# Queries and keys copied to the scores' layout in two column halves, all copies issued by SyncE

## Chip, cores and metric

The kernel runs on the 8 cores of one Trainium2 chip, one image of the batch on each core, with no exchange between cores. The metric is device microseconds (us) of the slowest core. Before the change three runs gave 999.95, 1002.03 and 1001.86 us, a median of 1001.86 us.

## What is computed

An image of 56 x 56 positions with 64 channels is a sequence of 3,136 tokens. The reference runs a similarity stage, a Conformer-like block and a mixture of experts over it. The change lies between the projection of queries and keys and the attention scores of the middle block:

```python
h = _ln(x, a_ng, a_nb)
qkv = (h @ qkv_w.T + qkv_b).reshape(B, T, 3, H, hd)        # T = 3136, H = 4, hd = 16
...
scores = jnp.einsum('bhqd,bhkd->bhqk', q, k) * hd ** (-0.5)
...
bias = rel_bias[idx].transpose(2, 0, 1)                    # relative position, from sines and cosines
attn = jax.nn.softmax(scores + bias[None], axis=-1)
o = jnp.einsum('bhqk,bhkd->bhqd', attn, v)
```

## The kernel before

The program is a chain of blocks. In a block each engine has an instruction stream of its own, and streams wait for each other by semaphores. At a block's end all five engines (TensorE, VectorE, ScalarE, GpSimd, SyncE) meet at a barrier: none begins the next block before the last has issued everything of this one. A DMA counts as issued when the engine has handed it over; that its data has landed is a matter of a semaphore of its own.

**The block of the projection (lines 733 to 883).** TensorE projects queries and keys into a packed layout, 7 column chunks of 448 tokens (`NQC`, `QC`), in each chunk a matmul for the queries and one for the keys (line 750), 14 in all. Of each, ScalarE writes a high half in f16 (line 817, `qk_hi`; the tensors are `Z2` and `G`, called `Q4` and `K4` in this block) and an f32 copy (line 821, `qk_copied`), and GpSimd subtracts the two into the low half in f16 (line 872, `low_ready`; the tensor `XHL`, called `LO4`). In the packed layout head h holds partitions 32h to 32h + 31. The score matmul wants another layout, in `QB` (queries) and `KB` (keys): for each head three groups of 32 rows beneath each other, high, high and low for the queries against high, low and high for the keys. The helper `scatter` (line 857) copies one group: 4 DMAs, one per head, each of 32 rows with all 3,136 columns, 196 KB. There are 6 groups, so 24 DMAs: 4 groups from the high halves, issued by SyncE after all 14 high halves (line 882), and 2 from the low halves, issued by GpSimd after its last subtraction (line 876).

Beside this, TensorE and VectorE find the maxima of the first 192 queries (lines 683, 688 and 695), TensorE projects the values (line 758), and at the end the maxima go through VectorE (lines 703 to 709), TensorE (lines 717, 721) and ScalarE (line 728, four copies into two further rows of `QB`).

**The block of attention (lines 886 to 1026).** TensorE first waits for all 24 copies (`high_landed`, `low_landed`) and then goes through 7 query chunks, the first of 192 queries, each over 25 key tiles of 128 keys. For a tile there are 4 score matmuls, one per head (line 940), 4 exponentials on ScalarE (line 977), 4 matmuls with the values (line 912), and steps that find the maxima of the next chunk: two matmuls on TensorE (line 683) and one reduction over 896 columns on VectorE (line 695). Two pairs of banks hold the steps, so the third step needs the first reduction. The order on TensorE is written by hand: `"01aV2bc3"`, scores of heads 0 and 1, steps, values, scores of head 2, steps, scores of head 3. VectorE first does `dve_lone_heads` (lines 979 to 987: six memsets and two multiplications), which nothing uses before chunk 2, and then the reductions. ScalarE's first instruction is a table load (line 1005) of the set that its functions since line 808 (copy, logarithm, exponential) already use.

Of the kernel before, what the change touches and what calls it, by code (L numbers as in the profile page):

```python
# [26 lines left out]
HEADS, HD = 4, 16  # L27
QC = 448
NQC = T // QC
# [15 lines left out]
SCORE_ROWS = 32  # L45
# [24 lines left out]
LN_EXP = "natural_log_exp_and_others"  # L70
# [6 lines left out]
def build(nc, x, tables, trig, iota, sel, params, dw, w_conv, w_f1u, w_f1d, w_f2u, w_f2d,  # L77
          wqk, wv, wo, w_pw1, w_pw2, w_gate, b_gate, w_e1, w_e2, w_e3, out):
    with ExitStack() as ctx:
        def sb(name, shape, dt=F32):  # L80
            return ctx.enter_context(nc.sbuf_tensor(name, shape, dt))
# [35 lines left out]
        QB = sb("QB", [128, HEADS, T], F16)  # L117
        KB = sb("KB", [128, HEADS, T], F16)
# [33 lines left out]
        Q4, K4 = HI4  # L152
        F4 = prf[:, 0:4 * QC].rearrange("p (a n) -> p a n", a=4)
        LO4 = [XHL[:, part, :] for part in range(2)]
# [17 lines left out]
        def isem(name):  # L172
            return sem(name)
# [14 lines left out]
        feat_ready, qk_ready, qk_hi, qk_copied, low_ready, v_ready, v_copied, v_zeroed = [  # L188
            isem(n) for n in ("feat_ready", "qk_ready", "qk_hi", "qk_copied", "low_ready", "v_ready", "v_copied", "v_zeroed")]
        qm_zeroed, qm_ready, lone_set, qp_ready = isem("qm_zeroed"), isem("qm_ready"), isem("lone_set"), isem("qp_ready")  # L190
        high_landed, low_landed = isem("high_landed"), isem("low_landed")
# [52 lines left out]
        with nc.Block() as block:  # L244
# [8 lines left out]
            @block.sync  # L253
            def _(sp):
                for s, n in CREDITS:
                    sp.sem_inc(s, n)
                load_image(sp)
                for dst, src in loads:
                    sp.dma_start(dst, src).then_inc(weights_loaded, 16)
# [378 lines left out]
        def full_tiles(m):  # L638
            return AWIDTHS[m] // ATILE

        def half_tile(m):
            return AWIDTHS[m] % ATILE > 0

        def steps_per_kc(m):
            return HEADS // 2 * full_tiles(m) + half_tile(m)
# [16 lines left out]
        def pe_max_step(pe, m, p):  # L662
            g = steps_before(m) + p
            kc, n = divmod(p, steps_per_kc(m))
            keys, bank = slice(QC * kc, QC * (kc + 1)), 3 + 2 * (g % 2)

            if m == 2 and p == 0:
                pe.wait_ge(qp_ready, 2)
            pe.wait_ge(max_read[g % 2], g // 2 + 1)

            def operands(h, queries):
                if m == 1:
                    return QB[0:MROW, h, queries], KB[0:MROW, h, keys]
                if m:
                    rows = slice(2 * SCORE_ROWS * (h // 2), 2 * SCORE_ROWS * (h // 2 + 1))
                    return QP[rows, h % 2, queries], K4[rows, keys]
                return QM[:, h, queries], K4[:, keys]

            if n < HEADS // 2 * full_tiles(m):
                t, pair = divmod(n, 2)  # L680
                for e in range(2):
                    q, k = operands(heads_of(m, pair)[e], slice(AT0[m] + ATILE * t, AT0[m] + ATILE * (t + 1)))
                    mm = pe.matmul(ps[:, bank + e, 0:QC], q, k, start=True, stop=True)  # L683
            else:
                for h in range(HEADS):
                    half = slice(HTILE * (h % 2), HTILE * (h % 2 + 1))
                    q, k = operands(h, slice(AT0[m + 1] - HTILE, AT0[m + 1]))
                    mm = pe.matmul(ps[half, bank + h // 2, 0:QC], q, k, start=True, stop=True)
            mm.then_inc(max_ready, 1)
# [41 lines left out]
        with nc.Block() as block:  # L731
# [3 lines left out]
            VALUES_AFTER = [10, 12, 14, 16, 18, 20, 20]  # L735
            assert QKBANK[0] != VBANK[(VGROUPS - 1) % 2]
            PER_KC = steps_per_kc(0)
            assert AWIDTHS[0] <= QC

            @block.tensor  # L740
            def _(pe):
# [11 lines left out]
                def project_values(g):  # L753

                    if g >= 2:
                        pe.wait_ge(v_copied, g - 1)
                    for j in range(4 * g, min(4 * g + 4, KT)):
                        mm = pe.matmul(ps[:, VBANK[g % 2], 128 * (j % 4):128 * (j % 4) + 128], hS[:, key0(j):key0(j) + 128], wv_sb[:, :], start=True, stop=True)
                    mm.then_inc(v_ready, 1)
# [15 lines left out]
                for kc in range(NQC):  # L775

                    pe.wait_ge(qk_hi, 2 * (kc + 1))
                    for n in range(PER_KC):
                        pe_max_step(pe, 0, PER_KC * kc + n)
                        if n < 2 and 2 * kc + n + 2 < NQC:  # L780
                            project(2 * kc + n + 2)
                        for g, step in enumerate(VALUES_AFTER):
                            if step == PER_KC * kc + n:
                                project_values(g)
# [70 lines left out]
                    dve_max_step(dve, 0, p)  # L855
                dve_max_of_chunk(dve, 0)

            def scatter(queue, dst, k, src, landed):

                for h in range(HEADS):  # L860
                    queue.dma_start(dst[SCORE_ROWS * k:SCORE_ROWS * (k + 1), h, :],
                                    src[SCORE_ROWS * h:SCORE_ROWS * (h + 1), :]).then_inc(landed, 16)

            @block.gpsimd
            def _(pool):
                pool.memset(QM[:, :, :], 0.0).then_inc(qm_zeroed, 1)
                pool.memset(V[0:KDUP, KT - 1, :], 0.0).then_inc(v_zeroed, 1)
                for u in range(2 * NQC):
                    cols = slice(QC * (u // 2), QC * (u // 2 + 1))
                    pool.wait_ge(qk_hi, u + 1)  # L870
                    pool.wait_ge(qk_copied, u + 1)
                    pool.tensor_tensor(LO4[u % 2][:, cols], F4[:, u % 4, :], HI4[u % 2][:, cols], ALU.subtract).then_inc(low_ready, 1)

                pool.wait_ge(low_ready, 2 * NQC)
                for dst, k, src in ((KB, 1, LO4[1]), (QB, 2, LO4[0])):
                    scatter(pool, dst, k, src, low_landed)

            @block.sync
            def _(sp):

                sp.wait_ge(qk_hi, 2 * NQC)
                for dst, k, src in ((QB, 0, Q4), (KB, 0, K4), (QB, 1, Q4), (KB, 2, K4)):
                    scatter(sp, dst, k, src, high_landed)


        with nc.Block() as block:  # L886
# [18 lines left out]
            def pe_values(pe, i, k):  # L905
                w = AWIDTHS[i]
                if k == 0:

                    pe.wait_ge(o_copied, i + 1)
                pe.wait_ge(exp_ready, i * NEXP + (EXP_SLOTS + HEADS * (k + 1)))  # L910
                for h in range(HEADS):
                    mm = pe.matmul(ps[32 * h:32 * h + 32, 7, 0:w], V[:, k, 32 * h:32 * h + 32], PR[:, k % PV_SLOTS, h, 0:w],  # L912
                                   start=(k == 0), stop=(k == KT - 1))
                mm.then_inc(o_part, 1)
# [36 lines left out]
            def pe_chunk(pe, i):  # L951
                for j in range(KT):
                    for what in ORDER[i]:
                        if what in "0123":
                            pe_scores(pe, i, j, int(what))
                        elif what in PARTS:
                            m, steps = steps_at(i, j, PARTS.index(what))
                            for p in steps:
                                pe_max_step(pe, m, p)
                        elif j >= LAG:  # L960
                            pe_values(pe, i, j - LAG)
                        elif i:
                            pe_values(pe, i - 1, KT + j - LAG)
                    if i < LAST and j == KT - 2:
                        pe.wait_ge(exp_ready, i * NEXP + (ROWS_N + 1))
                        pe_max_rows(pe, i + 1, ROWS_N % EXP_SLOTS)
# [26 lines left out]
            @block.tensor  # L993
            def _(pe):

                pe.wait_ge(high_landed, 16 * 4 * HEADS)
                pe.wait_ge(low_landed, 16 * 2 * HEADS)
                for i in range(NAC):
                    pe_chunk(pe, i)
                for k in range(KT - LAG, KT):  # L1000
                    pe_values(pe, LAST, k)

            @block.scalar
            def _(act):
                act.preload_act_table_set(LN_EXP)
                for i in range(NAC):
                    act_chunk(act, i)

# [626 lines left out]
```

## Time and profile before

| | before |
|---|---|
| runs, us | 999.95, 1002.03, 1001.86 (median 1001.86) |
| the profiled execution, us | 999.86 |
| its span on the slowest core (core 6) | 997.8 |
| spans of the eight cores | 990.9 to 997.8 |
| TensorE busy | 920.4 us (92%) |
| VectorE busy | 682.5 us (68%) |
| ScalarE busy | 662.5 us (66%) |
| GpSimd busy | 141.6 us (14%) |

The span runs from the first to the last instruction of a core; the profiled execution took 2.1 us more than the longest span. TensorE is busy in nearly all of the 40 slices of the span; busy shares are an average over stages with different limits, so a place in the program has to be read by itself.

### The profile page before, as it was taken

To read this page: it belongs to the slowest core of one execution; us is meant where nothing else is said; L and a number is where in the kernel's file an instruction comes from. 1 tells how busy PE (TensorE), PEld (TensorE's weight loads), DVE (VectorE), ACT (ScalarE), POOL (GpSimd) and SP (SyncE) were. 2 spreads that over 40 slices of the span, in tenths; PEclk is the share of its full clock that TensorE was granted. 3 is DMA by queue.
4 is the path that set the end of the run, shared out by engine and by line. 5 is a ranking of instruction groups with operands and counts; after the bars stand their busy time and mean duration, and the time that the engine had idled before them with its cause. 6 is when DMAs were issued, how large, how long until landed. Compare 5 with 4: busy or idle time off the path is not lost. (4 is left out here: it accounts for less than half of the span.)

```text
span 997.8 us, 15314 instructions; the slowest of 8 cores (990.9 to 997.8 us)
## 1 busy us (share of the span) xinstructions
PE 920.4 (92%) x5892; PEld 325.8 (33%) x5892; DVE 682.5 (68%) x959; ACT 662.5 (66%) x1287; POOL 141.6 (14%) x128
## 2 busy tenths in 40 slices
PE   4989999899598999999999999999998998899998
PEld 3433333444333222222222222222244444333333
DVE  3667777337699898887887888840038526877775
ACT  3645565875356668777778787789974476555564
POOL 0599000007000000000000000000020001234443
PEclk9999999998699899999999999999999998999999
DMA  8000000002600000000000000000000000000000
GB/s 202 2 1 1 1 1 1 0 1 60 134 1 1 1 2 1 1 1 1 1 1 1 1 1 1 2 1 1 1 1 1 2 0 1 1 11 6 6 6 10
DMA packets 10376, 11.64 MB, mean 12 GB/s; under 512 B 7904, under 2 KB 8736, under 8 KB 10144
## 3 DMA queue, kind: packets, MB, share of 16 engines
q1 hardware_dynamic: 9632, 8.41, 3.8%
q0 software_dynamic: 384, 1.61, 0.7%
q8 instruction: 46, 0.75, 0.3%
q10 hardware_dynamic: 288, 0.66, 0.2%
q14 instruction: 26, 0.21, 0.1%
HBM read 5.05 MB, written 0.80 MB: 6 GB/s over the span
## 5 line engine op out<-in xcount | busy, mean ns | idle before, releaser
L977 ACT ACTIVATE PR<-ps 128x512 f32<-128x512 f32 (+2 forms) x700 | 337.5, 545 | 108.3 <-PE ps L940 104.9
L695 DVE TENSOR_REDUCE pmx<-ps 128x2 f32<-128x896 f32 x343 | 357.4, 1088 | 62.6 <-PE ps L683 57.5
L940 PE MATMUL ps<-QB,KB 98*128 98x512 f16 (+2 forms) x700 | 196.8, 364 | 17.9 <-DMA KB<-G 8.4
L912 PE MATMUL ps<-PR,V 128*32 128x512 f32 (+2 forms) x1400 | 168.8, 556 | 0.0
L940 PEld LDWEIGHTS ps<-QB,KB 98*128 98x128 f16 x700 | 56.6, 98 | 223.2 <-ACT PR L977 158.9
L441 DVE TENSOR_TENSOR PR<-PR 128x784 f32<-128x784 f32 x100 | 99.6, 1039 | 39.1 <-ACT PR L531 39.1
L531 ACT ACTIVATE PR<-ps 128x784 f32<-128x784 f32 x100 | 76.8, 821 | 60.7 <-PE ps L405 60.7
L683 PE MATMUL ps<-G,hall 64*128 64x448 f16 x560 | 91.7, 363 | 9.9 <-DVE pmx L695 9.6
L1184 ACT ACTIVATE PR<-ps 128x448 f32<-128x448 f32 x112 | 61.0, 546 | 50.7 <-PE ps L1134 49.8
L1215 DVE TENSOR_TENSOR PR<-PR,ps 128x448 f32<-128x448 f32 x112 | 69.3, 621 | 34.3 <-ACT PR L1184 34.3
L424 PE MATMUL ps<-PR,V 128*64 128x392 f32 x400 | 80.2, 521 | 3.8 <-DVE PR L441 3.7
L1496 POOL TENSOR_SCALAR X<-X,par 128x392 f32<-128x392 f32 x4 | 5.1, 1286 | 476.3 <-POOLq L886 476.3
L1134 PE MATMUL ps<-XHL,e_hi 64*128 64x448 f16 x448 | 72.3, 356 | 0.0
L1228 POOL TENSOR_TENSOR PR<-PR 128x448 f32<-128x448 f32 x48 | 54.6, 1137 | 104.3 <-DVE PR L1204 104.3
L405 PE MATMUL ps<-XHL 64*128 64x392 f16 x600 | 58.8, 330 | 0.9 <-PEq L244 0.9
L1054 PE MATMUL ps<-PR,e 128*64 128x448 f32 x224 | 55.2, 571 | 4.8 <-DVE PR L1204 4.8
L1134 PE MATMUL ps<-XHL,e_lo 64*128 64x448 f16 x224 | 49.9, 353 | 0.0
L991 DVE COPY XHL<-ps 128x512 f32<-128x512 f32 (+2 forms) x7 | 4.4, 622 | 59.8 <-PE ps L912 59.8
L912 PEld LDWEIGHTS ps<-PR,V 128*32 128x32 f32 x1400 | 27.9, 108 | 48.1 <-issue 27.5
L683 PEld LDWEIGHTS ps<-G,hall 64*128 64x128 f16 x560 | 22.1, 94 | 64.8 <-issue 36.4
L405 PEld LDWEIGHTS ps<-XHL 64*128 64x128 f16 x600 | 25.4, 95 | 45.7 <-ACT PR L531 27.8
L424 PEld LDWEIGHTS ps<-PR,V 128*64 128x64 f32 x400 | 24.4, 139 | 40.8 <-DVE PR L441 21.5
(214 smaller groups left out, 914.0 us busy)
## 6 DMA issues: line engine op xcount, KB each, us to landing
QB<-Z SPq DMA_DIRECT2D x8, 196.0 KB, 5.3
KB<-G SPq DMA_DIRECT2D x8, 196.0 KB, 7.4
KB<-in_w_e SPq DMA_DIRECT2D x2, 512.0 KB, 8.5
xt<-in_x SPq DMA_DIRECT2D x2, 392.0 KB, 6.6
KB<-XHL POOLq DMA_DIRECT2D x4, 196.0 KB, 6.6
QB<-XHL POOLq DMA_DIRECT2D x4, 196.0 KB, 8.9
out<-V SPq DMA_DIRECT2D x7, 112.0 KB, 2.0
tab<-in_tables ACTq DMA_DIRECT2D x1, 576.0 KB, 4.2
```

The costliest lines, as they stand in the source:

```text
L405: mm = pe.matmul(ps[:, 2 * s + h, 0:CH], XHL[rows, key_part, key0(j):key0(j) + 128], XHL[rows, part, ds(i * CH + HALF * h, CH)], start=(t ...
L424: mm = pe.matmul(ps[64 * h:64 * h + 64, 6 + i % 2, 0:CH], T0[:, k, :], SM[:, n % NSM, CH * h:CH * (h + 1)], start=(k == 0), stop=(k == KT ...
L441: dve.tensor_tensor(SM[:, n % NSM, :], r, r, ALU.mult).then_inc(simsq_ready, 1)
L531: act.activation(RL[:, n % RELU_SLOTS, :].rearrange("p (h n) -> p h n", h=2), ps[:, 2 * s:2 * s + 2, 0:CH], ACT.Relu).then_inc(relu_ready, 1)
L683: mm = pe.matmul(ps[:, bank + e, 0:QC], q, k, start=True, stop=True)
L695: dve.tensor_reduce(pmx[:, 2 * n:2 * n + 2, kc:kc + 1], ps[:, 3 + 2 * (g % 2):5 + 2 * (g % 2), 0:QC], AX.X, ALU.max).then_inc(max_read[g % ...
L912: mm = pe.matmul(ps[32 * h:32 * h + 32, 7, 0:w], V[:, k, 32 * h:32 * h + 32], PR[:, k % PV_SLOTS, h, 0:w], start=(k == 0), stop=(k == KT - 1))
L940: pe.matmul(ps[:, score_bank(i, n), 0:AWIDTHS[i]], KB[0:MROW + 2, h, key0(j):key0(j) + 128], QB[0:MROW + 2, h, chunk(i)], start=True, stop ...
L977: act.activation(PR[:, j % PV_SLOTS, h, 0:AWIDTHS[i]], ps[:, score_bank(i, n), 0:AWIDTHS[i]], ACT.Exp).then_inc(exp_ready, 1)
L1134: mm = pe.matmul(ps[:, 2 * s + k, 0:QC], w[rows, e, :], XHL[rows, part, ds(i * QC, QC)], start=(n == 0), stop=(n == len(terms) - 1))
L1184: act.activation(SL[:, e % NH, :], ps[:, 2 * hidden_slot(i, e), 0:QC], ACT.Silu).then_inc(gsilu_ready, 1)
L1215: dve.tensor_tensor(HB[:, e % NH, :], SL[:, e % NH, :], ps[:, 2 * hidden_slot(i, e) + 1, 0:QC], ALU.mult).then_inc(hid_ready, 1)
```

## The change

Line numbers of the changed kernel are shifted by up to 3 against those of the kernel before. The table of column halves is new: chunks 0 to 3 (1,792 columns) and chunks 4 to 6 (1,344 columns). SyncE goes through it; for each half it waits for the high halves of that part, issues 16 DMAs, waits for the low halves and issues 8. GpSimd issues none. The table load at the start of attention is taken out.

```diff
+            SCATTERED = [(0, 4), (4, NQC)]
...
-            def scatter(queue, dst, k, src, landed):
+            def scatter(queue, dst, k, src, cols, landed):
 
                 for h in range(HEADS):
-                    queue.dma_start(dst[SCORE_ROWS * k:SCORE_ROWS * (k + 1), h, :],
-                                    src[SCORE_ROWS * h:SCORE_ROWS * (h + 1), :]).then_inc(landed, 16)
+                    queue.dma_start(dst[SCORE_ROWS * k:SCORE_ROWS * (k + 1), h, cols],
+                                    src[SCORE_ROWS * h:SCORE_ROWS * (h + 1), cols]).then_inc(landed, 16)
...
-                pool.wait_ge(low_ready, 2 * NQC)
-                for dst, k, src in ((KB, 1, LO4[1]), (QB, 2, LO4[0])):
-                    scatter(pool, dst, k, src, low_landed)
-
             @block.sync
             def _(sp):
-
-                sp.wait_ge(qk_hi, 2 * NQC)
-                for dst, k, src in ((QB, 0, Q4), (KB, 0, K4), (QB, 1, Q4), (KB, 2, K4)):
-                    scatter(sp, dst, k, src, high_landed)
+                for first, end in SCATTERED:
+                    cols = slice(QC * first, QC * end)
+                    sp.wait_ge(qk_hi, 2 * end)
+                    for dst, k, src in ((QB, 0, Q4), (KB, 0, K4), (QB, 1, Q4), (KB, 2, K4)):
+                        scatter(sp, dst, k, src, cols, high_landed)
+                    sp.wait_ge(low_ready, 2 * end)
+                    for dst, k, src in ((KB, 1, LO4[1]), (QB, 2, LO4[0])):
+                        scatter(sp, dst, k, src, cols, low_landed)
...
-                pe.wait_ge(high_landed, 16 * 4 * HEADS)
-                pe.wait_ge(low_landed, 16 * 2 * HEADS)
+                pe.wait_ge(high_landed, 16 * 4 * HEADS * len(SCATTERED))
+                pe.wait_ge(low_landed, 16 * 2 * HEADS * len(SCATTERED))
...
             def _(act):
-                act.preload_act_table_set(LN_EXP)
                 for i in range(NAC):
                     act_chunk(act, i)
```

SyncE's stream in the block of the projection, before the change, from the barrier at its start (L878) to the branch at its end (L731); `Z`, `G` and `XHL` are the queries' high halves, the keys' high halves and the low halves:

```order
L878 UNCONDITIONAL_BRANCH
L861 DMA QB<-Z 32x3136 x4
L861 DMA KB<-G 32x3136 x4
L861 DMA QB<-Z 32x3136 x4
L861 DMA KB<-G 32x3136 x4
L731 UNCONDITIONAL_BRANCH
```

and with the change, the rows of DMAs that stand between the same two:

```order
L862 DMA QB<-Z 32x1792 x4
L862 DMA KB<-G 32x1792 x4
L862 DMA QB<-Z 32x1792 x4
L862 DMA KB<-G 32x1792 x4
L862 DMA KB<-XHL 32x1792 x4
L862 DMA QB<-XHL 32x1792 x4
L862 DMA QB<-Z 32x1344 x4
L862 DMA KB<-G 32x1344 x4
L862 DMA QB<-Z 32x1344 x4
L862 DMA KB<-G 32x1344 x4
L862 DMA KB<-XHL 32x1344 x4
L862 DMA QB<-XHL 32x1344 x4
```

SyncE issued 16 DMAs of 3,136 columns; it now issues 24 of 1,792 and then 24 of 1,344, 48 in all, the low halves' among them, and only then comes to the barrier.

ScalarE's stream at the border of the two blocks, before the change, from its last work in the projection's block to the first exponentials of attention:

```order
L728 ACTIVATE QB<-ps 2x192 x4
L731 UNCONDITIONAL_BRANCH
L1003 UNCONDITIONAL_BRANCH
L1005 ACT_TABLE_LOAD
L977 ACTIVATE PR<-ps 128x192 x96
```

and with the change:

```order
L728 ACTIVATE QB<-ps 2x192 x4
L731 UNCONDITIONAL_BRANCH
L1004 UNCONDITIONAL_BRANCH
L978 ACTIVATE PR<-ps 128x192 x96
L728 ACTIVATE QB<-ps 2x384 x4
```

The table load is gone and no other has come in its place.

## Rows read from the trace of the kernel before

**Rows 1.** Spans and granted TensorE clock, the slowest core
```profile
core 6: 997.8 us, clock 0.972
```
**Rows 2.** Waits of TensorE from 255 to 270 us, in total, times, longest
```profile
PE ps L940 <- DMA KB<-G: 8.4, 1, 8.4
```
**Rows 3.** Timeline at the blocks' border: start us, us, engine, line, what [idle before <-releaser]
```profile
258.06 1.35 ACT L728 ACTIVATE QB<-ps 2x192 f16<-2x192 f32 x4 [1.72 <-PE ps L721]
260.41 1.28 ACT L1005 ACT_TABLE_LOAD   x1 [1.00 <-PEq L731]
260.48 0.06 DVE L981 MEMSET lone<- 128x1 f32 x1 [3.82 <-PEq L731]
...
261.41 1.98 DVE L987 TENSOR_SCALAR hall<-Z,lone 128x3136 f16<-128x3136 f16 x2
...
266.43 0.66 PE L940 MATMUL ps<-QB,KB 98*128 98x192 f16 x3 [8.41 <-DMA KB<-G]
...
266.87 0.78 ACT L977 ACTIVATE PR<-ps 128x192 f32<-128x192 f32 x3 [5.18 <-PE ps L940]
...
267.88 2.09 DVE L695 TENSOR_REDUCE pmx<-ps 128x2 f32<-128x896 f32 x2 [4.49 <-PE ps L683]
```
**Rows 4.** Timeline of SyncE's queue, DMAs one by one: the first four, the last four
```profile
241.57 0.56 SPq L861 DMA_DIRECT2D QB<-Z  x1
242.18 0.59 SPq L861 DMA_DIRECT2D QB<-Z  x1
242.82 0.59 SPq L861 DMA_DIRECT2D QB<-Z  x1
243.45 0.66 SPq L861 DMA_DIRECT2D QB<-Z  x1
...
256.57 0.59 SPq L861 DMA_DIRECT2D KB<-G  x1
257.20 0.59 SPq L861 DMA_DIRECT2D KB<-G  x1
257.84 1.28 SPq L861 DMA_DIRECT2D KB<-G  x1
259.17 0.59 SPq L861 DMA_DIRECT2D KB<-G  x1
```
**Rows 5.** Issues from 241.56 to 241.59 us: count, KB each, us to landing
```profile
QB<-Z SPq DMA_DIRECT2D x1, 196.0 KB, 2.7
```
**Rows 6.** Windows: length, PE PEld DVE ACT POOL busy, PEclk, DMA share, GB/s
```profile
242.60:264.40 21.80, 13.04 (x90) 8.48 (x88) 16.08 (x25) 6.42 (x12) 4.76 (x9) 0.87 1.01 220
...
258.00:260.00 2.00, 0.02 (x1) 0.00 (x0) 0.00 (x0) 1.28 (x4) 0.00 (x0) 0.63 0.99 198
260.00:262.00 2.00, 0.00 (x0) 0.00 (x0) 0.94 (x7) 1.28 (x1) 0.00 (x0) 0.50 1.02 220
...
273.00:276.00 3.00, 3.00 (x19) 1.24 (x17) 2.04 (x3) 1.10 (x4) 0.00 (x0) 0.57 0.00 0
276.00:279.00 3.00, 2.56 (x28) 1.04 (x26) 3.00 (x4) 1.52 (x6) 0.00 (x0) 1.00 0.00 0
```
**Rows 7.** Timeline: high halves 8 and 14, low half 8, GpSimd's DMAs
```profile
233.69 0.54 ACT L817 ACTIVATE G<-ps 128x448 f16<-128x448 f32 x1
...
240.99 0.55 ACT L817 ACTIVATE G<-ps 128x448 f16<-128x448 f32 x1
...
234.85 1.03 POOL L872 TENSOR_TENSOR XHL<-PR,G 128x448 f16<-128x448 f32 x1
...
243.58 2.18 POOL L861 DMA_DIRECT2D KB<-XHL  x4 [0.31 <-POOL XHL L872]
```
**Rows 8.** Timeline of VectorE from 270 us, the reductions of attention
```profile
270.30 2.09 DVE L695 TENSOR_REDUCE pmx<-ps 128x2 f32<-128x896 f32 x2 [0.33 <-PE ps L683]
272.71 2.09 DVE L695 TENSOR_REDUCE pmx<-ps 128x2 f32<-128x896 f32 x2 [0.33 <-PE ps L683]
275.76 10.13 DVE L695 TENSOR_REDUCE pmx<-ps 128x2 f32<-128x896 f32 x10 [0.96 <-PE ps L683]
```
**Rows 9.** DMA issues of other lines: duration ns min/median/max; us to landing
```profile
L259 SPq DMA_DIRECT2D e<-in_w_e x1: 432/432/432, 16.2 to 16.2; - x1
...
out<-V SPq DMA_DIRECT2D x7, 112.0 KB, 2.0
```

## Prediction, made before the change was run

> **What bounds the kernel now.** Begin with the spans: the slowest core took 997.8 us [rows 1], and the profiled execution 999.86 us, 2.0 us less than the median of the runs (1001.86). All sums below are made against that execution on that core and then carried to the median. The change touches only the border between projection and attention, so the next view is who waits there. TensorE waits once, 8.4 us, for the copies into `KB` [rows 2]. That is the whole prize of any edit here: 0.84% of the time.
>
> The timeline shows what ends the wait [rows 3]. ScalarE's last copy ends at 258.06 + 1.35 = 259.41. VectorE starts the next block at 260.48, TensorE at 266.43. SyncE's last issue ends at 259.17 + 0.59 = 259.76 [rows 4], so the block's end is set by SyncE, 0.35 us after ScalarE, and the barrier costs 0.72 us (259.76 to 260.48). TensorE then waits 6 us more: the last DMA lands 266.43 - 259.17 = 7.26 us after its issue began. The very first one, alone in the queue, needed 2.7 us [rows 5]. The difference is queueing. The windows say on what: from 242.6 to 264.4 the DMA engines are busy to 1.01 and move 220 GB/s [rows 6]. The copies are now bound by data, 21.8 us of it, beginning one microsecond after the last high half.
>
> **Part 1: an earlier start.** The old gate was high half 14, ready at 240.99 + 0.55 = 241.54; SyncE followed 0.03 us later [rows 7, 4]. The new gate is high half 8, ready at 233.69 + 0.54 = 234.23 [rows 7]. SyncE starts at 234.26, 7.31 us earlier. Low half 8 is ready at 234.85 + 1.03 = 235.88 and the last ones before 243.58, where GpSimd's DMAs used to begin [rows 7]; by the pitch below SyncE comes to them at 244.3 and later, so none of the new waits is felt, and nobody is queued behind SyncE but its own DMAs.
>
> **Part 2: 48 issues on one queue.** SyncE had 16, GpSimd 8; the halves double them and the move puts all on SyncE. The price of an issue that nothing stalls: the first starts are 0.61, 0.64 and 0.63 us apart, and 256.57 to 257.84 gives 0.635 [rows 4]. I take 0.63; these are DMAs of the same form, 32 rows from one part of the on-chip memory to another, only with longer rows. The bounds are 0.61 (the smallest distance) and 0.70 (the fourth, 0.66 us and the gap of 0.04, when GpSimd had begun to issue too). The 48th issue starts at 234.26 + 47 x 0.63 = 263.87 and ends at 264.46, against 259.76: the barrier comes **4.7 us later**. Nothing covers this: ScalarE is done at 259.4 and VectorE earlier.
>
> **Part 3: the data.** At 220 GB/s a DMA of 196 KB needs 0.91 us, one of 112 KB 0.52 and one of 84 KB 0.39. The old ones took longer than an issue, so the queue filled; the new ones take less than 0.63, so it should stay empty and each DMA lands as if alone. That is 2.7 us less the smaller data, 2.7 - 0.91 + 0.39 = 2.2 for the last. Bounds: 2.0, the median of seven 112 KB stores at the program's end [rows 9], and 2.7. The tail of 7.26 us becomes 2.2, **5.1 us shorter**. TensorE restarts at 263.87 + 2.2 = 266.07, against 266.43: -0.36 us. The bound has passed from data to issue, and the early start is spent on the 32 further issues.
>
> **Part 4: VectorE behind the barrier.** Its work on lone heads lasted from 260.48 to 261.41 + 1.98 = 263.39, 2.91 us, hidden under TensorE's wait. Now it starts at 264.46 + 0.72 = 265.18 and ends at 268.09. The first maxima are there 1.45 us after the restart (266.43 to 267.88 [rows 3]), at 267.52. So the first reduction begins at 268.09, against 267.88: +0.21 us. In these first tiles VectorE works 2.09 us of each 2.41 and idles 0.33 [rows 8], so one tile gives that back. Were the slack gone, the cost would be the full 0.21.
>
> **Part 5: the table load.** 1.28 us on ScalarE from 260.41, with its next work at 266.87 [rows 3]: worth nothing now, hidden under the copies. It would stay hidden even behind the later barrier, ending near 266.4 with the first exponential due at 266.07 + 0.44 = 266.5. Between 0 and 1.28 I take 0.
>
> **Part 6: GpSimd** loses 8 issues of about 0.55 us each (2.18 / 4 [rows 7]); it reached the barrier long before SyncE, so 0.
>
> **Clock.** TensorE's granted clock falls right after it goes idle (mean 0.63 from 258 to 260, then 0.50, that is 1.2 GHz) and is back at 2.4 GHz near 275.6 (0.57 then 1.00 [rows 6]), some 9 us after the restart. At the lower level two reductions' worth of steps take 2.41 us, at the full one VectorE is the bound, 10 in 10.13 us [rows 8]. The idle time begins in the same place and ends within a microsecond of the old one, so I count 0; 3 us more at the lower level would cost about 3 x 0.38 / 2.41 = 0.5.
>
> **Sum.** Between -0.36 (TensorE's restart) and +0.21 (VectorE's first reduction), say -0.1: 999.76 for the profiled execution, 1001.8 against the median. A measurement of this kernel can tell about 0.2%, 2.0 us, from no change: I forecast **no difference**.
>
> **A rule weighed.** The trace has 0.59 us for an issue beside 0.52 and 0.39 us of data per new DMA: issuing is the dearer of the two. The Trainium skill (DMA: Bandwidth & Descriptors, "Issuing engines are not separate DMA queues") says that issuing from several engines saves only the sequencer's time, "which is usually small relative to the DMA itself". By that rule the move to SyncE is free, issue hides under data, and the time would be that of the first rival. For 196 KB the two were 0.59 against 0.91, so the row speaks against applying it to the halves.
>
> **Rival A, faster: issues are cheap.** Loads from main memory were issued in 0.43 us [rows 9], with the gap 0.48. Then the 48th issue starts at 256.8 and lands at 259.0; the data, 21.8 us from about 1.0 us after 234.26, ends near 257.1, in agreement. The barrier is then ScalarE's, 259.41 + 0.72 = 260.1: TensorE restarts 6.3 us earlier, VectorE's first reduction comes at 263.04, 4.8 us earlier. About -5: **996.9**. For it: that row, and the early start is real. Against: all unstalled copies of this form took 0.56 to 0.59, with rows of the same number.
>
> **Rival B, slower: the queue still stalls.** SyncE's issues stall today while many DMAs have not landed, even when GpSimd's are through (1.28 us for the last but one [rows 4]). If the limit is a number of DMAs and not of bytes, 48 meet it more often than 16. From 256.57 to 259.76 four took 0.80 each. With 0.80 the 48th starts at 271.86, TensorE restarts at 274.06 (+7.6), VectorE's first reduction comes at 271.86 + 0.59 + 0.72 + 2.91 = 276.08 (+8.2): about +8, **1009.8**. It decides from a pitch of (266.43 + 2.0 - 2.2 - 234.26) / 47 = 0.68 on. Against it: the DMAs of halves leave the queue faster than they come.
>
> **Rival C: the change does less than it says**, a load comes back or DMAs stay whole. The instruction streams show 24 DMAs of each half and no load before the exponentials; with no chance of its own.
>
> **Numbers.** Forecast (pitch 0.61 to 0.68): 0.72. A: 0.11. B, pitch over 0.68: 0.17. The forecast's own range is 47 x 0.02 + 0.36 = 1.3 us below to 2.0 above, and the runs scatter 1.9 below and 0.2 above their median. The range goes from 998.0 (1001.86 - 1.3 - 1.9, and a little into A) to 1006.5 (pitch 0.73, about half of B); left out are half of each rival and some scatter, 0.18. Scatter moves 0.04 of the forecast's chance over the 2.0 us: faster 0.12, same 0.68, slower 0.20.
>
> **What would show it.** Right: 48 issues with starts 0.63 us apart from about 7.3 us before the last high half; DMA share well under 1; SyncE's last issue ending some 5 us after ScalarE's last copy; the last landing 2.2 us after its issue; TensorE's wait still near 8 us; VectorE's first reduction led by its own lone heads. Wrong: starts 0.5 us apart with TensorE back 2 us after its last matmul (A), or issues of over 1 us among the 48 (B), or landings that grow along the queue.

## The result, and the profile after

The changed kernel is slightly slower. 20 runs have a median of 1003.88 us, 20 runs of the kernel before one of 1001.86 us; the ratio is 1.0020, with a 95% interval of 1.0010 to 1.0029. That is 2.0 us, just at the bound of 0.2% beyond which I had called it slower. The forecast was 1001.8 us, no difference. The time lies in the range, but the direction is real and was not forecast.

The spans of the eight cores in the profiled execution (1004.35 us), to be read beside [rows 1]:

```profile
core 0: 1000.4 us, clock 0.968
core 1: 1002.2 us, clock 0.966
core 2: 997.4 us, clock 0.973
core 3: 998.8 us, clock 0.970
core 4: 996.2 us, clock 0.974
core 5: 994.2 us, clock 0.976
core 6: 994.8 us, clock 0.977
core 7: 999.5 us, clock 0.968
```

Cores differ by 8 us in one execution of either kernel, so a single core's span says little about 2 us. Two things say more: places measured from a fixed point on each core, and means over the cores of all runs. The mean span over the cores is 997.8 us with the change (18 runs) and 995.7 us for the kernel before (19 runs, those timed beside the first four experiments below, since only their spans are kept); with standard errors of 0.2 and 0.3 the difference is again 2 us. (Disturbed runs are left out of means and ratios.)

The timeline of SyncE's queue on core 6, in fours, answers to [rows 4]:

```profile
232.11 2.46 SPq L862 DMA_DIRECT2D QB<-Z  x4
234.62 2.50 SPq L862 DMA_DIRECT2D KB<-G  x4
237.17 2.50 SPq L862 DMA_DIRECT2D QB<-Z  x4
239.72 2.50 SPq L862 DMA_DIRECT2D KB<-G  x4
242.25 2.50 SPq L862 DMA_DIRECT2D KB<-XHL  x4
244.79 2.49 SPq L862 DMA_DIRECT2D QB<-XHL  x4
247.33 2.50 SPq L862 DMA_DIRECT2D QB<-Z  x4
249.87 4.05 SPq L862 DMA_DIRECT2D KB<-G  x4
253.96 2.82 SPq L862 DMA_DIRECT2D QB<-Z  x4
256.83 2.48 SPq L862 DMA_DIRECT2D KB<-G  x4
259.36 2.49 SPq L862 DMA_DIRECT2D KB<-XHL  x4
261.89 2.49 SPq L862 DMA_DIRECT2D QB<-XHL  x4
```

There are 48 issues, back to back. Ten of the twelve fours take 2.5 us: a pitch of 0.63 us, whether a DMA has 112 or 84 KB. Two do not, with 4.05 and 2.82. One by one, the first lines are the stalled one and its neighbours, and the last two the pause at the second place:

```profile
249.87 0.59 SPq L862 DMA_DIRECT2D KB<-G  x1
250.51 2.14 SPq L862 DMA_DIRECT2D KB<-G  x1
252.69 0.59 SPq L862 DMA_DIRECT2D KB<-G  x1
...
254.60 0.59 SPq L862 DMA_DIRECT2D QB<-Z  x1
255.64 0.51 SPq L862 DMA_DIRECT2D QB<-Z  x1
```

The issue at 250.51 takes 2.14 us, 1.55 too many. Between 255.19 and 255.64 there is a gap of 0.45 where all others are 0.04. The queues and issues in the window from 250.5 to 252.4 us (packets, MB, share of 16 engines):

```profile
q1 hardware_dynamic: 88, 0.16, 33.7%
q8 instruction: 1, 0.02, 5.6%
...
KB<-G SPq DMA_DIRECT2D x1, 84.0 KB, 3.6
```

The copies use a third of the engines' time, so data is not short. But one large packet of instructions is on the way (q8 is marked so), and it alone takes 5.6% of 16 engines for 1.9 us, which is 1.7 us of one engine. The DMA issued into it lands after 3.6 us and the one ahead of it after 3.7, where others of this size need 2.1. The same kind of packet stands beside a stall in the kernel before: in its window from 257.3 to 258.8 us, beside the 1.28 us issue of [rows 4],

```profile
q1 hardware_dynamic: 70, 0.29, 98.2%
q8 instruction: 1, 0.02, 5.7%
```

The stall goes with the packet and not with a count of DMAs. In the kernel before a long issue overlaps this packet on six of the eight cores (on the other two SyncE is through by then), with the change and in whole_on_sync (below) on all eight; it is the 14th to 16th issue before, the 21st or 22nd in whole_on_sync and the 30th to 32nd with the change. That the packet causes the stall is the reading that fits all of these; no run took the packet away.

The border of the blocks on core 6, to be read beside [rows 3]:

```profile
255.91 1.35 ACT L728 ACTIVATE QB<-ps 2x192 f16<-2x192 f32 x4 [1.72 <-PE ps L721]
...
265.10 0.06 DVE L982 MEMSET lone<- 128x1 f32 x1 [10.59 <-PEq L731]
...
266.00 0.64 PE L941 MATMUL ps<-QB,KB 98*128 98x192 f16 x3 [10.13 <-DMA QB<-XHL]
266.04 1.98 DVE L988 TENSOR_SCALAR hall<-Z,lone 128x3136 f16<-128x3136 f16 x2
...
266.41 0.78 ACT L978 ACTIVATE PR<-ps 128x192 f32<-128x192 f32 x3 [9.15 <-PE ps L941]
...
267.94 4.20 DVE L695 TENSOR_REDUCE pmx<-ps 128x2 f32<-128x896 f32 x4
```

ScalarE is done at 257.26, and TensorE waits 10.1 us, not 8.4. VectorE is kept from the block until 265.10, and its first reduction stands right behind its lone heads. The last DMA lands 2.1 us after its issue, where 2.2 was forecast:

```profile
QB<-XHL SPq DMA_DIRECT2D x1, 84.0 KB, 2.1
```

The cores reach the border at different times, so all kernels below are compared by distances in us from the end of the last high half, each the median of eight cores of a profile. Before, SyncE's last issue ends 18.0 after it, the first score matmul begins at 24.9, VectorE's first reduction at 26.3. With the change it is 23.9, 25.6 and 27.4. ScalarE's last copy ends at 17.9 in both.

### The profile page after: what moved, and what is told of

The parts are those of the page before. It is cut to its first block and busy times, and to the rows that moved or that the text cites. A ratio compares the mean times of both kernels' runs of the same rounds, so it can differ in the third digit from the quotient of the medians.

```text
span 1002.2 us, 15337 instructions; the slowest of 8 cores (994.2 to 1002.2 us)
## 1 busy us (share of the span) xinstructions
PE 924.5 (92%) x5892; PEld 328.8 (33%) x5892; DVE 682.5 (68%) x959; ACT 661.6 (66%) x1286; POOL 137.5 (14%) x120
## 5 line engine op out<-in xcount | busy, mean ns | idle before, releaser
L913 PEld LDWEIGHTS ps<-PR,V 128*32 128x32 f32 x1400 | 28.0, 109 | 48.4 <-issue 27.7
L405 PEld LDWEIGHTS ps<-XHL 64*128 64x128 f16 x600 | 25.4, 94 | 45.8 <-ACT PR L531 27.8
L424 PEld LDWEIGHTS ps<-PR,V 128*64 128x64 f32 x400 | 24.4, 139 | 40.8 <-DVE PR L441 21.5
```

Of the source, the lines that this page charges most:

```text
L405: mm = pe.matmul(ps[:, 2 * s + h, 0:CH], XHL[rows, key_part, key0(j):key0(j) + 128], XHL[rows, part, ds(i * CH + HALF * h, CH)], start=(t ...
L424: mm = pe.matmul(ps[64 * h:64 * h + 64, 6 + i % 2, 0:CH], T0[:, k, :], SM[:, n % NSM, CH * h:CH * (h + 1)], start=(k == 0), stop=(k == KT ...
```

## Experiments

Every ratio is to the kernel before, timed beside it. The three middle columns are the distances just defined.

| kernel | last issue ends | first score | first reduction | ratio (95% interval) |
|---|---|---|---|---|
| before | 18.0 | 24.9 | 26.3 | 1 |
| the change | 23.9 | 25.6 | 27.4 | 1.0020 (1.0010 to 1.0029) |
| load_back | 24.3 | 25.9 | 27.8 | 1.0021 (1.0010 to 1.0032) |
| whole_on_sync | 18.1 | 25.4 | 26.8 | 1.0026 (1.0011 to 1.0041) |
| three_parts | 36.4 | 37.9 | 39.9 | 1.0168 (1.0145 to 1.0191) |
| lone_early | 24.1 | 25.7 | 27.2 | 1.0030 (1.0016 to 1.0044) |
| low_on_gpsimd | 17.8 | 19.4 | 21.3 | 0.9940 (0.9921 to 0.9959) |
| high_halves_only | 18.0 | 19.6 | 21.5 | 0.9945 (0.9926 to 0.9965) |
| low_gpsimd_lone | 18.1 | 19.7 | 21.1 | 0.9957 (0.9941 to 0.9972) |
| gate_plus_04 | 17.8 | 25.1 | 26.6 | 1.0010 (0.9993 to 1.0027) |
| gate_plus_17 | 20.3 | 27.1 | 28.5 | 1.0018 (1.0004 to 1.0032) |
| filler_before | 18.2 | 24.6 | 25.5 | 1.0001 (0.9991 to 1.0010) |
| filler_change | 24.2 | 25.8 | 27.7 | 1.0023 (1.0014 to 1.0032) |
| filler_low_gpsimd | 17.8 | 19.4 | 21.3 | 0.9958 (0.9946 to 0.9970) |

**Low halves back on GpSimd.** Against the changed kernel:

```diff
+                pool.wait_ge(low_ready, 2 * NQC)
+                for dst, k, src in ((KB, 1, LO4[1]), (QB, 2, LO4[0])):
+                    scatter(pool, dst, k, src, slice(0, T), low_landed)
...
-                    sp.wait_ge(low_ready, 2 * end)
-                    for dst, k, src in ((KB, 1, LO4[1]), (QB, 2, LO4[0])):
-                        scatter(sp, dst, k, src, cols, low_landed)
...
-                pe.wait_ge(low_landed, 16 * 2 * HEADS * len(SCATTERED))
+                pe.wait_ge(low_landed, 16 * 2 * HEADS)
```

> GpSimd issues the 8 DMAs of the low halves again, whole and after its last subtraction; SyncE issues the high halves in two column halves, 32 DMAs. My theory (48 issues on one queue at 0.62 to 0.63 us, plus stalls of 1.3 to 2 us, set the restart of TensorE): SyncE is done before ScalarE's last copy, so the barrier is ScalarE's again, and TensorE's first score matmul comes 18.6 to 19.5 us after the last high half, against 24.9 before the change and 26.6 with it; VectorE's first reduction of attention 21.5 us after it, behind its lone heads. Time 0.995 of the kernel before, at most 0.997. Rival (the copies are bound by data or by a queue that fills, whoever issues them): 24 to 25 us and no difference.

It came out so: 19.4, 21.3 and 0.9940. SyncE's queue, one stretch (columns as in [rows 6]) and the border, core 6:

```profile
234.24 2.47 SPq L862 DMA_DIRECT2D QB<-Z  x4
236.75 2.50 SPq L862 DMA_DIRECT2D KB<-G  x4
239.29 2.50 SPq L862 DMA_DIRECT2D QB<-Z  x4
241.83 2.50 SPq L862 DMA_DIRECT2D KB<-G  x4
244.37 4.11 SPq L862 DMA_DIRECT2D QB<-Z  x4
248.53 5.01 SPq L862 DMA_DIRECT2D KB<-G  x4
253.58 3.56 SPq L862 DMA_DIRECT2D QB<-Z  x4
257.18 2.49 SPq L862 DMA_DIRECT2D KB<-G  x4
...
248.00:250.00 2.00, 2.00 (x15) 1.48 (x14) 1.87 (x3) 0.60 (x1) 0.00 (x0) 1.00 1.05 259
...
258.04 1.35 ACT L728 ACTIVATE QB<-ps 2x192 f16<-2x192 f32 x4 [1.72 <-PE ps L721]
...
261.24 0.66 PE L942 MATMUL ps<-QB,KB 98*128 98x192 f16 x3 [3.23 <-DMA KB<-G]
```

The first 16 issues are bound by issue as in the change. From 244.4 on, with GpSimd's DMAs beside them, data binds again (the DMA engines are busy to 1.05) and SyncE stalls. But the last of 32 ends at 259.67, 0.28 us after ScalarE's last copy (259.39), and TensorE's wait is 3.2 us. The early start pays when 16 issues fewer stand on the queue.

**All 24 whole on SyncE.**

```diff
-            SCATTERED = [(0, 4), (4, NQC)]
+            SCATTERED = [(0, NQC)]
```

> All 24 DMAs whole, all on SyncE, after the last high half, no table load. My theory (issues cost 0.63 us, data 0.91 us per DMA, so data hides them): first score matmul 24.5 to 25.5 us after the last high half, time 1.000 of the kernel before, within 0.001. Rival (moving the low halves to SyncE is what costs, not the doubled count): over 26.5 us and 1.002.

The restart is as expected (25.4): moving the low halves without splitting costs half a microsecond there and nothing at the barrier. The ratio is not: 1.0026, of which 0.5 us explain a fifth. I had expected 1.000, and 1.002 was the figure of the rival (moving the low halves to SyncE is what costs), though that rival's restart of over 26.5 did not come. So a shift of the restart is not the whole cost; this is taken up below.

**The table load put back.**

```diff
             def _(act):
+                act.preload_act_table_set(LN_EXP)
                 for i in range(NAC):
                     act_chunk(act, i)
```

> The changed kernel with the table load at the start of attention put back. My theory (the load is hidden): first exponential within 0.1 us of the changed kernel's, time 1.002 of the kernel before, as the changed kernel. Rival (the load would show behind the later barrier): up to 1.3 us more, 1.003.

Its ratio is the change's. Its first exponential is 0.3 us later than there (26.3 against 26.0) and not within the 0.1 I expected, but SyncE's last issue is as much later, and the exponential stands 0.4 us behind the first score matmul in both. The load is free.

**Three parts.**

```diff
-            SCATTERED = [(0, 4), (4, NQC)]
+            SCATTERED = [(0, 3), (3, 5), (5, NQC)]
```

> Three column parts (chunks 0 to 2, 3 and 4, 5 and 6), all on SyncE: 72 DMAs, started after high half 6, some 9.3 us before the last. My theory (issue bound): 71 x 0.63 = 44.7 us, with stalls of about 2 us and 2.1 us to land 39 to 40 us from the last high half to the first score matmul, 13 us more than with the change; time 1.014 to 1.016 of the kernel before. Rival (data bound, the parts only start earlier): 27 us or less and no difference to the change.

72 issues take from -9.4 to 36.4 us, 0.635 each. With the same data, 24 more issues at 0.6 us and a start 2.1 us earlier move the first score matmul by 12.3 us against the change, to 37.9 where I expected 39 to 40. That the copies were bound by issue is shown. The ratio (expected: 1.014 to 1.016) is above its range all the same.

**The wait behind the barrier.** VectorE's lone heads are moved to where it waits:

```diff
                 dve_max_of_chunk(dve, 0)
+                dve.wait_ge(v_ready, VGROUPS)
+                dve_lone_heads(dve)
...
             @block.vector
             def _(dve):
-                dve_lone_heads(dve)
```

> The changed kernel with VectorE's work on lone heads done at the end of the projection's block, where VectorE waits for the barrier anyway. If VectorE behind the barrier costs anything (it began its first reduction 1.8 us after the first score matmul, 1.45 before the change), the reduction comes 1.45 us after the score matmul again, which itself stays at 25.6 us after the last high half: time 1.0015 of the kernel before, 0.0005 less than the change. Rival (hidden in the slack of VectorE): 1.002, as the changed kernel.

> Low halves issued whole by GpSimd, high halves in two column halves by SyncE, and VectorE's lone heads in the projection's block. Restart of TensorE 18.7 to 20.1 us after the last high half as without the last edit; first reduction 1.45 us after it (20.9 at the median core) and not 21.3. Time 0.993 of the kernel before. Rival (lone heads hidden): 0.994, as without it.

In both, VectorE's first reduction comes 1.43 us after the first score matmul again, and neither became faster: 1.0030 and 0.9957, each with an interval that overlaps that of the kernel without the edit. So no cost of the late VectorE is seen, within intervals of some 1.5 us either way, and the slack of part 4 is enough to cover it.

**A pure delay of the copies**, in the kernel before:

```diff
                 sp.wait_ge(qk_hi, 2 * NQC)
+                sp.wait_ge(qk_copied, 2 * NQC)
```

> The kernel before, unchanged but for SyncE's gate: it also waits for the last f32 copy, which ends 0.43 us after the last high half. A pure delay of the copies. Theory (a shift of the restart costs more than itself, because TensorE's granted clock stays at the lower level for longer and falls again later): first score matmul 25.2 to 25.4 us after the last high half (24.9 before), mean granted clock of the stretch from 250 to 300 us lower than before on most cores, as in the run with 24 whole DMAs on SyncE, and time 1.001 to 1.003 of the kernel before. Rival (a delay costs what it is): 1.0004, no difference.

and with `low_ready` in place of `qk_copied`:

> The kernel before, but SyncE also waits for the last low half, 1.73 us after the last high half. Theory of the clock: first score matmul 26.3 to 26.6 us after the last high half, time 1.003 of the kernel before, within 0.001. Rival (a delay costs what it is): 1.0017.

The first moved the restart by 0.3 us, its interval holds both theories, and the granted clock from 250 to 300 us did not fall (0.825 in the mean of the cores, as before). The second moved the restart by 2.2 us, to 27.1 where I expected 26.3 to 26.6, and cost 1.0018, 1.8 us: about what the delay is. Its granted clock from 250 to 300 us was 0.774, as low as with the change (0.778). The test is a weak one: the interval reaches from 0.4 to 3.2 us, and by the mean span of the cores, used below, it cost 2.6 us with a standard error of 0.5. So the theory that a delay costs more than itself is not confirmed, and not refuted either.

**TensorE kept busy while it waits**, with matmuls nobody reads:

```diff
+        def pe_filler(pe, n, bank):
+            for _ in range(n):
+                pe.matmul(ps[:, bank, 0:QC], K4[:, 0:128], Q4[:, 0:QC], start=True, stop=True)
...
+                pe_filler(pe, 6, QKBANK[1])
                 pe_max_rows(pe, 0, QKBANK[0])
+                pe_filler(pe, 8, QKBANK[1])
...
+                pe_filler(pe, 22, 0)
                 pe.wait_ge(high_landed, 16 * 4 * HEADS)
```

> The kernel before with matmuls on TensorE whose result nobody reads, where it waits: 6 ahead of the maxima's turn, 8 behind it, 22 at the start of attention (448 columns of f16, about 0.19 us each at 2.4 GHz, so 4.2 us of the 5.9 us between barrier and restart). Copies and all other work as before. Theory of the clock (a part of each time here is the lower level that follows TensorE's idle stretch): the granted clock from 250 to 300 us rises from 0.83 towards 1.00, the first score matmul stays 24.9 us after the last high half, and 9 us at 2.41 instead of 2.03 us a tile come back: 1.5 us or more, time 0.997 to 0.9985 of the kernel before. Rival (the clock's stretch costs nothing, VectorE being the bound): 1.000. If the clock falls all the same, the fillers run at 0.36 us each and delay the restart by 2 us: 1.002.

> The changed kernel with such matmuls: 6 ahead of the maxima's turn, 36 behind it (6.8 us at 2.4 GHz, of the 7.5 us until the barrier), 2 at the start of attention. Theory of the clock: its excess over the shift of the restart goes, and more: first score matmul still 25.6 us after the last high half, granted clock from 250 to 300 us near 1.00, time 0.9985 to 1.000 of the kernel before. Rival (the change's excess has another cause, such as GpSimd's missing DMAs): 1.002 as the change.

> The low halves issued whole by GpSimd, the high ones in two column halves by SyncE, and such matmuls: 6, 7 and 2. Theory of the clock: restart 19.4 us after the last high half as without them, the clock from 250 to 300 us near 1.00, time 0.991 to 0.993 of the kernel before. Rival: 0.994 to 0.995, as without them.

The fillers raised the mean granted clock over all cores and runs from 0.974 to 0.980, and bought nothing: 1.0001. The other two are no better than without them: 1.0023, which was the rival's figure (another cause, such as GpSimd's missing DMAs), and 0.9958. The windows of core 0 in the first one show what the clock did:

```profile
260.00:265.00 5.00, 4.04 (x23) 1.92 (x21) 2.34 (x8) 1.47 (x2) 0.00 (x0) 1.00 0.99 214
265.00:270.00 5.00, 3.27 (x18) 1.36 (x17) 2.43 (x3) 1.78 (x7) 0.00 (x0) 0.97 0.03 9
270.00:275.00 5.00, 4.90 (x24) 2.09 (x23) 3.84 (x4) 2.20 (x8) 0.00 (x0) 0.50 0.00 0
275.00:280.00 5.00, 5.00 (x30) 2.05 (x28) 3.64 (x4) 1.75 (x7) 0.00 (x0) 0.50 0.02 3
```

Columns: length, busy time of TensorE, its weight loads, VectorE, ScalarE and GpSimd, then clock, DMA share and GB/s. The fillers hold the clock at 2.4 GHz to the restart, but on core 0 it falls some 3 us behind it and stays at 1.2 GHz for 10 us of work (3.4 to 6.8 us on the other cores). In the kernel before it is at 1.2 GHz for 17 us, and nearly half of those are TensorE's wait, where the clock costs nothing. On core 0 the fillers bought back mostly that half. Between first exponential and the end of chunk 0, time at 1.2 GHz went from 10.3 to 7.1 us, and the chunk from 54.0 to 53.4 us (means of eight cores).

**The part that pays, alone.** The kernel before with SyncE's high halves split, and nothing else of the change:

> The kernel before with one part of the change: SyncE's high halves in two column halves (32 DMAs), GpSimd's low halves whole as before, the table load kept. The same as the run with the low halves on GpSimd but for the table load. Theory (48 issues on one queue are what cost): restart 19.4 us after the last high half, first exponential at most 0.3 us later than there since the load of 1.28 us now begins at the barrier, 18.5 us after the last high half, and ends at 19.8; time 0.994 to 0.996 of the kernel before. Rival (the gain measured there was chance or came from the missing load): 0.998 or more.

Restart 19.6, first exponential 0.2 us later than without the load, ratio 0.9945. The gain of low_on_gpsimd is confirmed by a second measurement, and it does not come from the missing load.

## Where the rest of the 2 us is

Seven stretches of the two profiles, as means over the eight cores, in us:

| stretch | before | the change |
|---|---|---|
| start to the last high half | 240.7 | 240.2 |
| to the first exponential | 25.1 | 26.1 |
| attention, chunk 0 | 54.0 | 55.4 |
| chunk 1 | 65.7 | 65.9 |
| chunks 2 to 6 | 334.4 | 334.2 |
| to the experts' block | 122.3 | 122.4 |
| the experts' block | 152.7 | 153.7 |

The border itself takes 1.0 us. Chunk 0 and the experts' block (the mixture of experts at the end) take 1.4 and 1.1 us more, and nothing in them was edited. Both spent more time at 1.2 GHz: 13.8 us against 10.3 in chunk 0, and 7.6 against 3.4 in the experts' block. Core 0 from 266 to 284 us, before and with the change (columns as above), shows it best, where the difference is large:

```profile
266.00:284.00 18.00, 16.64 (x113) 6.73 (x112) 16.43 (x17) 8.83 (x32) 0.00 (x0) 0.80 0.00 1
```

```profile
266.00:284.00 18.00, 17.10 (x85) 6.97 (x85) 14.54 (x18) 7.39 (x27) 0.00 (x0) 0.56 0.00 0
```

TensorE is as busy, and gets through 85 matmuls instead of 113. Over all cores of 13 profiles (104 cores, all but high_halves_only) a stretch lasts longer by 0.26 us for each microsecond at 1.2 GHz in chunk 0 (correlation 0.8), by 0.35 in chunk 1 and by 0.25 in the experts' block (both over 0.9).

These two rows must not be read as the change's own. The 3.4 us of the kernel before in the experts' block is the least of all 14 profiles; gate_plus_04 and high_halves_only have 6.5 and 9.3 us there, and blocks of 153.4 and 154.1 us. And chunk 0, measured from its first exponential to that of chunk 1, takes 52.8 us before and 54.2 with the change, but also 53.7 in low_on_gpsimd and 53.6 in high_halves_only, which are faster kernels.

One profile exaggerates, since its cores were 3.2 us longer in the mean where all runs give 2.0. Over all runs the mean granted clock of the cores is 0.9738 before and 0.9724 with the change, which is 0.0014 / 0.5 of 998 us, 2.8 us more at the lower level. At 0.25 to 0.35 that is 0.7 to 1.0 us, an estimate. With the 1.0 us of the border it makes 1.7 to 2.0 of the 2.0 us measured. It is a soft one: part of the time at the lower level lies in TensorE's wait, where it costs nothing, and the kernel before has a clock of 0.9738 to 0.9745 from one set of runs to the next. For whole_on_sync the same sum is 0.5 us and, at a clock of 0.9701, 1.9 to 2.6 us, so 2.4 to 3.1 against 2.7 measured on the mean of the cores.

This is an account that fits, not a cause that was shown. The experiments made to show it did not: gate_plus_17 cost 1.8 us (2.6 on the mean of the cores) where the account has over 3, and filler_change stayed at 1.0023 with a mean clock of 0.978. Why the lower level lasts longer after a restart half a microsecond or so later stays open.

One rival stands. In all six kernels in which SyncE issues every copy (the change, load_back, whole_on_sync, three_parts, lone_early, filler_change) the time exceeds the shift of the restart, by 1.1 to 3.8 us; in the seven others it departs from the shift by -0.5 to +1.3 us. Each single figure is uncertain by 1 to 2 us. Something in taking the low halves from GpSimd may thus cost a microsecond or more beyond the restart; no run separates this from the clock.

## Why the prediction was wrong

**What bounds the kernel now: right.** Data bound the copies, and TensorE's wait was the prize: with the early start kept and fewer issues on the queue (low_on_gpsimd) it shrank on core 6 from 8.4 to 3.2 us, and the time by 6 us.

**Part 1, the early start: right.** SyncE starts 7.28 us before the end of the last high half on seven cores (7.22 on core 5), and none of its new waits is felt.

**Part 2, the 48 issues: this is the step that was mis-sized.** "I take 0.63" is the pitch of every issue that nothing stalls. But I multiplied by 47 and left no room for a stall. From first start to last end the queue took 31.2 us at the median core (32.3 on core 6), where the prediction has 30.2. On core 6 this is the whole miss of the restart: 24.5 us after the last high half by the prediction, 26.6 in the trace. The row that should have warned me was in the prediction: the 1.28 us issue of [rows 4]. I read it as a full queue and gave it to rival B. It coincides with a packet of instructions on one of the 16 engines, and such a packet comes in this stretch in the kernel before and in the changed one. Before, data had queued up behind the engines (the last DMAs landed over 7 us after their issue), so a stall of the issue could hide; with the change the queue of issues alone sets the end, and the stall is on the path.

**Part 3, the landing: right but for the stall.** DMAs land 2.1 to 2.3 us after their issue, the last 2.1 (forecast 2.2); only the few around the packet take 2.3 to 3.7. Together with part 2 the restart was to come 0.36 us earlier and came 0.7 us later at the median core.

**Part 4, VectorE: right in kind, larger in size.** First reduction 1.1 us later and not 0.21, since SyncE ended later; lone_early and low_gpsimd_lone show no gain from taking away what it adds beyond the restart.

**Part 5: right.** load_back ran like the change.

**Part 6: right at the barrier, open for the whole time.** In whole_on_sync the move to SyncE leaves the barrier where it was (18.1 against 18.0), but costs 2.6 us in all with a restart only 0.5 us later. Putting 8 issues back on GpSimd is what turns the change into a gain.

**The clock: the second step that failed.** "The idle time begins in the same place and ends within a microsecond of the old one, so I count 0." That it costs 0 does not follow. Time at 1.2 GHz grew (the mean granted clock is 0.9724 against 0.9738), by the estimate above at a cost of 0.7 to 1.0 us over all runs. That the term was put at 0 without a row for it is the failed step; how much of the rest is the clock's stays open.

**The rivals.** A's price of 0.43 did not hold for these DMAs. Its reason, that issue is small beside the transfer, is the rule of the Trainium skill (DMA: Bandwidth & Descriptors, "Issuing engines are not separate DMA queues"), and this trace disagrees with it for these DMAs: 0.63 us of SyncE for 84 KB, whose data needs 0.39 us at 220 GB/s. Its size of the prize was right: the restart at the barrier behind ScalarE that it describes is what low_on_gpsimd reached, at 0.994. B was right that stalls remain; its cause, a limit on the number of DMAs, does not fit, since the long issue came with the packet and not with a count. The mean pitch of 0.65 stayed under its 0.68.

The range held the time. The forecast of no difference failed by the two steps named, the size of part 2 and the clock at 0, and both were errors to the same side: a stall and a lower clock can only add.

## What to carry to other kernels

When a change turns a stream of transfers from bound by data into bound by issue, every stall of the issuing queue that used to be free is on the path: take the mean pitch of a long stretch, stalls included, not the pitch of the smooth part. Splitting transfers to start early pays only while issues x price stays under the time that is being hidden; here 32 issues on one queue and 8 on another gave 0.994, and 48 on one gave 1.002 (24 whole ones on one gave 1.003, of which the restart explains only a fifth). And with a barrier at a block's end, the issuing engine's last issue, and not the landing, set here the earliest moment at which all others went on.

## What the runs showed of the hardware

- The price of an issue does not depend on the size: 0.63 us for 196, 112 and 84 KB alike on core 6, 0.62 on core 1.
- On core 6, while one of the 16 DMA engines was busy with a packet of instructions for 1.7 us, a DMA's landing took 3.6 us instead of 2.1 and SyncE's issue 2.14 us instead of 0.59, with the engines as a whole at a third of their capacity. On all eight cores the packets of 0.9 to 1.7 us stand beside issues of 0.98 to 2.14 us.
- The long issue is one of the 30th to 32nd on all eight cores, with 0.98 to 2.14 us. A second pause of 0.45 us comes ahead of the 35th issue, also on all eight. It does so in three_parts too, where that issue comes some 3 us earlier against the last high half, so it goes with the place in SyncE's stream; its cause is not shown.
- Cores that do the same work differ by 8 us in one execution, and the longest has the lowest clock (1002.2 us at 0.966, against 994.2 at 0.976).
- Raising the mean granted clock from 0.974 to 0.980 with matmuls that nobody reads gained nothing (1.0001).
